# Sparse attention and expert layer: masks written to DRAM and read back, shift stores issued first, weights loaded by expert, exponentials 44 tiles behind the maxima

## The diff under test

Five things change, in the attention stage:

- The mask rows of heads 1 to 15 no longer go from `em` to `qa` in eight copies of 16 KB. One store writes `em` of a head to DRAM (`wide`), a head or more ahead, and two loads bring it into `qa`.
- SyncE issues the eight stores of a head's shift ahead of the loads for the head after next. Before, six operand loads and four mask copies stood ahead of them.
- The weights `gate` and `up`, before one load of 1920 KB each at heads 3 and 4, come as 128 KB per expert, one of each at every head from 1 on. The rows of `x` come in eight loads, at heads 4 to 11, instead of two. The waits count accordingly.
- The small loads for the two halo tokens are spread over heads 0 to 2.
- LAG goes from 48 to 44 steps, and the shift of a head is made at step 3 of the next one instead of step 5.

```diff
@@ -200,7 +200,7 @@
                 sp.wait_ge(expanded, 1)
-                load_masks(sp, qa, em, 0, 0, range(0, KCH // 2), mask_at[0][0])
+                load_masks(sp, qa, em, 0, 0, range(0, KCH // 2), mask_at[0])
                 sp.wait_ge(block_rows_in, 16 * 4)
@@ -582,7 +582,7 @@
-def attend(nc, t, scr, keep, att, early):
+def attend(nc, t, scr, keep, att, gu_w, w_in, xin, x_in):
@@ -603,7 +603,7 @@
         ALL = HEADS * TILES
-        LAG = TILES + 16
+        LAG = TILES + 12
         RINGS = 3
@@ -648,7 +648,8 @@
         shift_in = [[sem(f"shift_in{k}_{kc}") for kc in range(KCH)] for k in range(2)]
-        subtracted = sem("subtracted")
+        subtracted, wide_stored = sem("subtracted"), sem("wide_stored")
+        mask_in = [sem(f"mask_in{k}") for k in range(2)]
         s1_ready, s1_free = sem("s1_ready"), sem("s1_free")
@@ -660,12 +661,11 @@
         MAX_IN = 16 * 6
-        MASKS_IN = 16 * KCH
         EXP_IN = 16 * 6
...
-        SHIFT_AT = 5
+        SHIFT_AT = 3
         V_LAG = 2
@@ -728,6 +728,15 @@
+                def store_masks(h):
+                    sp.dma_start(scr["wide"][h].rearrange("c k r t -> (c k r) t"), em[:, h % EMS]).then_inc(wide_stored, 16)
+
+                def load_masks_of(h):
+                    sp.wait_ge(wide_stored, 16 * h)
+                    for c in range(QCH):
+                        sp.dma_start(qa[2 * HD:3 * HD, h % 2, :, c * CHUNK:(c + 1) * CHUNK],
+                                     scr["wide"][h, c].rearrange("k r t -> r k t")).then_inc(mask_in[h % 2], 16)
+
                 def store_shift(h):
@@ -736,44 +745,56 @@
-                def halo_rows():
-
-                    sp.wait_ge(out_stored, 16 * 3)
+                def halo_mask_rows(c):
+
                     per = NBLK // KCH
+                    if c == 0:
+                        sp.wait_ge(out_stored, 16 * 3)
                     for i in range(HALO):
-                        for c in range(KCH):
-                            at = c * HROWS + i * HEADS
-                            sp.dma_start(hmask[at:at + HEADS], scr["mask"][:, HALO_B, c * per:(c + 1) * per]).then_inc(rows_in, 16)
-
-                def halo_sums_in():
+                        at = c * HROWS + i * HEADS
+                        sp.dma_start(hmask[at:at + HEADS], scr["mask"][:, HALO_B, c * per:(c + 1) * per]).then_inc(rows_in, 16)
+
+                def halo_low_rows():
                     for i in range(HALO):
...
                         sp.dma_start(hlow[own_rows], scr["lowm"][:, HALO_B]).then_inc(rows_in, 16)
+
+                def halo_maxima_and_x():
                     sp.dma_start(hrow[:], scr["rm"].rearrange("(o n) b -> o n b", o=1)).then_inc(rows_in, 16)
...
-                load_masks(sp, qa, em, 0, 1, range(KCH), mask_at[0][1])
-                sp.wait_ge(expanded, 2)
-                for c in range(QCH):
-                    load_masks(sp, qa, em, 1, c, range(KCH), mask_at[1][c])
+                load_masks(sp, qa, em, 0, 1, range(KCH), mask_at[1])
+                for h in (1, 2):
+                    sp.wait_ge(expanded, h + 1)
+                    store_masks(h)
+                    if h == 1:
+                        load_masks_of(1)
                 for h in range(HEADS):
+                    store_shift(h)
                     if h + 2 < HEADS:
                         load_max(h + 2)
-                        sp.wait_ge(expanded, h + 3)
-                        load_masks(sp, qa, em, h + 2, 0, range(KCH), mask_at[h % 2][0])
-                    store_shift(h)
-                    if h + 2 < HEADS:
-                        load_masks(sp, qa, em, h + 2, 1, range(KCH), mask_at[h % 2][1])
+                        load_masks_of(h + 2)
                     if 1 <= h < HEADS - 1:
                         load_exp(h + 1)
-
+                    if h + 3 < HEADS:
+                        sp.wait_ge(expanded, h + 4)
+                        store_masks(h + 3)
+
+                    if h == 0:
+                        halo_mask_rows(0)
+                        halo_mask_rows(1)
                     if h == 1:
-                        halo_rows()
+                        halo_mask_rows(2)
+                        halo_low_rows()
                     if h == 2:
-                        halo_sums_in()
-                    if 3 <= h < 3 + len(early):
-                        dst, src, done = early[h - 3]
-                        sp.dma_start(dst, src).then_inc(done, 16)
+                        halo_mask_rows(3)
+                        halo_maxima_and_x()
+                    if h >= 1:
+                        sp.dma_start(gu_w[:, h - 1, 0], t["gate"][:, h - 1]).then_inc(w_in, 16)
+                        sp.dma_start(gu_w[:, h - 1, 1], t["up"][:, h - 1]).then_inc(w_in, 16)
+                    if 4 <= h < 4 + OWN_T // P:
+                        c, j = divmod(h - 4, CHUNK // P)
+                        sp.dma_start(xin[:, c, j], t["x"][ds((h - 4) * P, P)]).then_inc(x_in, 16)
@@ -1003,8 +1024,10 @@
                         pe.wait_ge(max_in[h % 2], (h // 2 + 1) * MAX_IN)
-                    if u % (TILES // QCH) == 0:
-                        pe.wait_ge(mask_at[h % 2][u // (TILES // QCH)], (h // 2 + 1) * MASKS_IN)
+                    if h == 0 and u % (TILES // QCH) == 0:
+                        pe.wait_ge(mask_at[u // (TILES // QCH)], 16 * KCH)
+                    if h and u == 0:
+                        pe.wait_ge(mask_in[h % 2], 16 * QCH * ((h + 1) // 2))
                     if w % 2 == 0:
@@ -1310,7 +1333,7 @@
                     if i == 0:
-                        act.wait_ge(w_in, 16 * 2)
+                        act.wait_ge(w_in, 16 * 2 * EXPERTS)
                     if i == EXPERTS:
@@ -1397,7 +1420,7 @@
-                    dve.wait_ge(x_in, 16 * QCH)
+                    dve.wait_ge(x_in, 16 * (OWN_T // P))
                     a = att[:, :, ch * TJ:(ch + 1) * TJ].rearrange("p h j d -> p j h d")
@@ -1704,6 +1727,7 @@
         "rm": dram("s_rm", [HEADS, NBLK]),
+        "wide": dram("s_wide", [HEADS, QCH, KCH, HD, CHUNK], F16),
     }
@@ -1758,13 +1782,11 @@
                 "max_in": [kept_sem(f"max_in{k}") for k in range(2)],
-                "mask_at": [[kept_sem(f"mask_at{k}_{c}") for c in range(QCH)] for k in range(2)],
+                "mask_at": [kept_sem(f"mask_at{c}") for c in range(QCH)],
                 "exp_in": [kept_sem(f"exp_in{k}") for k in range(2)],
...
             prepare(nc, t, scr, keep)
-            tokens = [t["x"][ds(ch * CHUNK, CHUNK)].rearrange("(j p) d -> p j d", p=P) for ch in range(QCH)]
-            attend(nc, t, scr, keep, att, ((gu_w[:, :, 0], t["gate"], w_in), (gu_w[:, :, 1], t["up"], w_in),
-                                           (xin[:, 0], tokens[0], x_in), (xin[:, 1], tokens[1], x_in)))
+            attend(nc, t, scr, keep, att, gu_w, w_in, xin, x_in)
         ffn(nc, t, att, xh, hmv, hflag, identity, out, gu_w, w_in, xin, x_in)
```

More of the change, by code:

```diff
@@ L321, in _ @@
                 act.wait_ge(expanded, 1)
-                load_masks(act, qa, em, 0, 0, range(KCH // 2, KCH), mask_at[0][0])
+                load_masks(act, qa, em, 0, 0, range(KCH // 2, KCH), mask_at[0])
                 act.wait_ge(scores_copied, 1)
```

## The computation

```python
x = X                                   # [4, 2048, 256], 16 heads of 16
# attention, each head: 64 x 64 blocks of 32 x 32 scores
low = einsum(block means of Q, block means of K) * SCALE
hi_mask = (low - row_max + band * 5000 >= its 256th largest value)
hi = (Q K^T) * SCALE in the chosen blocks
max_vals = row maxima of hi;  attn = exp(hi - max_vals)
hi_out, hi_norm = attn @ V, attn.sum(-1)
low_attn = exp(low - row_max - 10000 * hi_mask) * 32;  low_out, low_norm likewise
out = (hi_out * hi_corr + low_out * low_corr) / (hi_norm * hi_corr + low_norm * low_corr + 1e-6)
x = layernorm(x + out)
# feed-forward: 15 experts of 256 x 128 x 256, top 2 of 16, and a shared branch with a causal convolution
x = layernorm(x + shared + sum_e combine[:, e] * (silu(x Wg_e) * (x Wu_e)) Wd_e)
```

## The kernel as it stood

| | before |
|---|---|
| times of three runs, us | 626.11, 661.63, 667.62 (median 661.63) |
| the profiled execution: its time, its span | 630.54, 628.7 |
| spans of the eight cores | 617.2 to 628.7 |
| TensorE, busy of the span | 555.5 us, 88% |
| VectorE | 490.3 us, 78% |
| ScalarE | 402.0 us, 64% |
| GpSimd | 164.6 us, 26% |

### Profiler output for the unedited kernel

The page is one execution under the profiler, slowest core; times in us unless marked ns, Lnnn a source line. Parts: engine busy times, 40 slices in busy tenths (PEclk is TensorE's granted clock), DMA queues, the critical chain, the costliest instruction groups (busy, mean ns, idle before and its releaser), DMA issues. The chain is left out here.

```text
span 628.7 us, 12275 instructions; the slowest of 8 cores (617.2 to 628.7 us)
## 1 busy us (share of the span) xinstructions
PE 555.5 (88%) x4579; PEld 218.2 (35%) x4579; DVE 490.3 (78%) x835; ACT 402.0 (64%) x779; POOL 164.6 (26%) x224
## 2 busy tenths in 40 slices
PE   1877868899999889999999999999948899899993
PEld 0523541122223222322223232233214456466652
DVE  3488779989899887999899999994137886886555
ACT  1443110079888876999899999997867588342222
POOL 8233007201220120122012220111023676422221
PEclk9999885579999997999999999999989899999998
DMA  8422920223357484454433554420031000000000
GB/s 218 124 81 84 135 45 15 48 40 62 55 90 163 95 180 84 75 98 86 80 65 57 85 89 74 70 44 10 6 109 61 1 2 1 0 2 35 0 1 33
DMA packets 31872, 40.90 MB, mean 65 GB/s; under 512 B 8707, under 2 KB 22405, under 8 KB 31686
## 3 DMA queue, kind: packets, MB, share of 16 engines
q1 hardware_dynamic: 31174, 39.50, 30.9%
q10 hardware_dynamic: 640, 0.64, 0.5%
HBM read 31.05 MB, written 4.59 MB: 57 GB/s over the span
## 5 line engine op out<-in xcount | busy, mean ns | idle before, releaser
L888 DVE TENSOR_REDUCE mx<-s 128x1 f32<-128x1024 f32 x256 | 297.3, 1218 | 22.9 <-PE s L1010 21.1
L866 ACT ACTIVATE pt<-s 128x512 f32<-128x512 f32 x512 | 272.4, 600 | 42.0 <-PE s L1026 39.1
L1010 PE MATMUL s<-ka,qa 64*128 64x512 f16 x512 | 170.8, 411 | 6.6 <-DVE mx L888 3.3
L1026 PE MATMUL s<-qa,ka 64*128 64x512 f16 x512 | 162.7, 389 | 9.4 <-issue 7.7
L1052 PE MATMUL acc<-pt,v 128*32 128x256 f32 x2048 | 165.7, 396 | 0.8
L1026 PEld LDWEIGHTS s<-qa,ka 64*128 64x128 f16 x512 | 36.2, 93 | 116.1 <-ACT pt L866 81.2
L1052 PEld LDWEIGHTS acc<-pt,v 128*32 128x32 f32 x2048 | 41.1, 108 | 102.0 <-ACT pt L866 61.8
L795 POOL TENSOR_TENSOR mb<-mfull,down 128x8 f16<-128x8 f32 x16 | 3.2, 202 | 219.5 <-DVE mfull L892 219.5
L1345 ACT ACTIVATE sg<-gu 128x512 f32<-128x512 f32 x32 | 19.1, 597 | 60.2 <-PE gu L1628 59.0
L1282 POOL TENSOR_TENSOR h_lo<-hh,h_hi 128x512 f16<-128x512 f32 x32 | 37.1, 1160 | 71.4 <-ACT h_hi L1333 71.4
L1501 DVE TENSOR_TENSOR hh<-sg,gu 128x512 f32<-128x512 f32 x32 | 21.9, 686 | 37.3 <-issue 32.8
(11 more groups left out here) (268 smaller groups left out, 607.6 us busy)
## 6 DMA issues: line engine op xcount, KB each, us to landing
qa<-s_q SPq DMA_DIRECT2D x96, 128.0 KB, 3.9
ka<-s_k SPq DMA_DIRECT2D x96, 64.0 KB, 4.1
qa<-em SPq DMA_DIRECT2D x254, 16.0 KB, 1.8
gu_w<-in_xt SPq DMA_DIRECT2D x4, 512.0 KB, 8.9
s_k<-parts SPq DMA_DIRECT2D x8, 256.0 KB, 2.3
gu_w<-in_gate SPq DMA_DIRECT2D x1, 1920.0 KB, 13.2
gu_w<-in_up SPq DMA_DIRECT2D x1, 1920.0 KB, 13.1
down_w<-in_down SPq DMA_DIRECT2D x1, 1920.0 KB, 8.7
```

The costliest lines, as they stand in the source:

```text
L866: nc.scalar.activation(pt[:, tile % PTS], s2[:, entry % RINGS], ACT.Exp, scale=1.0 / SCORE_UNIT).then_inc(s2_free, 1)
L888: nc.vector.reduce_max(mx[:, h % TINY, tq, half:half + 1], s1[:, entry % 2].rearrange("p a k -> p (a k)"), AX_X).then_inc(s1_free, 1)
L1010: mm = nc.tensor.matmul(s1[:, entry % 2, w % 2], qa[0:ROWS, h % 2, kc, tq * P:(tq + 1) * P], ka[0:ROWS, h % 2, kc * CHUNK:(kc + 1) * CHUNK ...
L1026: nc.tensor.matmul(s2[:, entry % RINGS], ka[ROWS:P, h % 2, k * P:(k + 1) * P], qa[ROWS:P, h % 2, k // 4, c * CHUNK:(c + 1) * CHUNK], start ...
```

## Timing with the edit

The edit saved 1.7% of the run time.

| | before | changed |
|---|---|---|
| times of four runs each, us | 626.11, 627.25, 661.63, 667.62 | 615.83, 616.31, 619.02, 632.58 |
| median, us | 644.44 | 617.66 |
| the profiled execution: its time, its span | 630.54, 628.7 | 619.02, 617.2 |
| spans of the eight cores | 617.2 to 628.7, mean 623.7 | 611.9 to 617.2, mean 613.9 |
| idle time of VectorE before the maxima, profiled core | 22.9 us | 8.7 us |

The upper two times of before and the last of the changed kernel are from runs in which a die ran at a lower granted clock, and such runs are left out of this and every other ratio here. The ratio is 0.9825, 95% interval [0.9802, 0.9849]: 1.75%, or 11 us, faster. That is a real gain, and within 2%. The heads are numbered from 0 here, and the length of a head is the time from the completion of the maxima (`mfull`) of the head before to that of its own.

A forecast was written before the change was run, and what follows sets the result against it. VectorE's maxima set attention's pace, with losses where TensorE waits for shift rows. Terms -2.5 - 6 + 1 = -7.5 us, from the profiled execution's 630.5 and the fastest run's 626.1, gave 620 us, range 610 to 655.

The forecast's parts named there:

- within 2%: Whole kernel: the outcome class given chance 0.51, beside faster 0.35 and slower 0.14.
- TensorE's wait for the shift rows is what starves VectorE: Attention: TensorE, working in order, waits at a head's first exponential score for its shift rows; VectorE then starves.
- Four steps less in the tail bring at most 2.5 us: Attention's tail of exponentials alone: LAG shortens it by four steps of 0.62 us, 2.5 us at most.
- The large loads cost 6 us: Two 1920 KB loads held up shift stores; spread over 15 heads they should hold up none, 6 us back.
- The shift's slack of 1.7 us shrinks to nothing, with 1 us lost: Head starts: shift needed 2.5 us earlier, made 1.2 us earlier; slack about nothing, 1 us lost over the heads.
- Fewer issues and less traffic of small copies change no time by themselves: DMA issues and small copies in attention: fewer of them were claimed to change no time by themselves.
- The operand and mask loads, issued later, still land 1 us before need: Loads issued later in exchange for earlier shift stores: claimed still to land about 1 us before need.
- Should the shift land late in every head, 20 us are lost: Counter-case: shift half a microsecond late, or masks delaying first maxima; twelve to fifteen heads lose 1.5 us each, about 640 us.

## Afterwards

### Why the prediction was half right

The main cause of the 11 us: VectorE's maxima hardly pause any more at a head's first exponential score, as the shift rows (mask minus maximum) that TensorE waits for there reach `qa` in time, although they are now wanted four steps sooner. VectorE's idle time before the maxima fell from 22.9 to 8.7 us on the slowest cores, and in the mean over the cores the last maxima are complete 7.7 us sooner; the four steps less behind them bring another 2.3 us. Three parts of the change do this together:

- SyncE issues the shift stores ahead of the operand and mask loads, so no data stands ahead of them in the queue. With only the loads put first again, and the stores issued at the same moment in most heads (4.1 us after the maxima), a head's second store took 2.3 to 4.2 us to land instead of 1.7 to 2.5, and the kernel was 2.4% slower than before.
- Masks by three DMAs instead of eight make the list of SyncE's issues short enough to start with the shift. With only the eight copies put back the gain of 11 us was gone (626.60 and 628.91 us).
- The shift made at step 3 lets the list begin 4.1 us after the maxima instead of 5.4 to 7.5. With LAG 48 and step 5 put back together, 8 us of the gain were gone.

LAG 44 and step 3 alone made the kernel before 4.8% slower, the new order alone 1.15% slower, and splitting the large loads alone made it 0.33% faster. The masks' way through DRAM was not tried alone, nor the earlier shift. What was lost by taking out one part (26, 9 to 11 and 8 us) adds up to far more than 11 us, as the parts depend on each other; these are not shares of the gain.

What the prediction said, point by point:

- *TensorE's wait for the shift rows is what starves VectorE.* Right: the pauses went with the late stores.
- *Four steps less in the tail bring at most 2.5 us.* Right for the tail, 2.3 us in the traces. But LAG and the shift's step together were worth 8 us: with both put back the ratio to the kernel before was 0.9956 instead of 0.9825. The shift's step was counted only by the slack that it leaves the exponentials; it also starts everything that SyncE issues for a head sooner. With LAG 48 alone put back the ratio was 0.9908, so the earlier step is worth some 3 us of the 8.
- *The large loads cost 6 us.* As a cost of heads 5 and 6 this was near: they got 7.9 us back on the profiled cores, 5.0 us in the mean over the cores. As a term of the sum it was mis-sized: splitting the loads alone brought 2 us in all, in part because the added issues made other heads longer (head 3 went from 21.1 to 24.4 us on core 0), and putting them back whole in the changed kernel cost 4 us by the times and 0.6 us by the mean of the spans.
- *The shift's slack of 1.7 us shrinks to nothing, with 1 us lost.* Right in mechanism: the second shift store lands 6.5 us after the maxima and is used after 6.6. Lost was 0.03 us a head (19.79 against 19.76).
- *"Fewer issues and less traffic of small copies change no time by themselves."* This step failed: a term was put at nothing without a reason. In the kernel before, SyncE's 28 issues for a head took about 16 us of a head's 19.8, and near 20 with the eight halo loads of head 1; in the changed kernel it is 13. A 16-KB copy takes 0.6 us to issue, no less than a load of 128 KB (0.4 to 0.5 us). The eight mask copies put back cost 9 to 11 us.
- *The operand and mask loads, issued later, still land 1 us before need.* No pause at a head's first maxima shows in the timeline of the changed kernel, but this needs the shift at step 3: with LAG 48 and step 5 put back the first maxima waited 0.15 to 0.5 us in several heads. What was overlooked is the halo row `xh` in the same list: head 4 became 1 to 3 us longer.
- *Should the shift land late in every head, 20 us are lost.* The kernel with the loads first again paid this price, 26 us over the changed one.

The size forecast, 7.5 us, was two thirds of the 11 us, and "within 2%" came out, with 620 us against 615.8 to 619.0. That is in part luck: 6 us for the large loads were too much in the sum, nothing for the shorter list was too little, and the two errors offset each other. The pauses of heads 1, 3 and 9, where SyncE was 1 to 2 us late with the stores, were in no term.

The Trainium skill, "DMA: Bandwidth & Descriptors", section "Queues, rings and completion order", says that on each DMA engine the descriptors of one ring are consumed in order. The traces agree: with the same time of issue (4.1 us after the maxima), the first two stores landed after 3.9 us behind 704 KB of loads and after 1.8 us with none ahead. The same page, section "Issuing engines are not separate DMA queues", calls the time to issue a DMA "usually small relative to the DMA itself". Here the trace shows 0.6 us to issue a 16-KB copy that lands in 1.8 us, and with 28 issues or more a head, 16 of them such copies, the issue was a limit.

What stays open: the mean spans and the times differ by up to 3 us on what the whole loads cost in the changed kernel; why head 4 took 1 to 2 us longer with LAG 48 than with 44; and the spread of the halo loads was not tried by itself.

### What to carry to other kernels

Where one engine issues all transfers in a fixed order, write down for one period the issue time of its list and the moment at which each entry is wanted; if the list nearly fills the period (here 16 to 20 of 19.8 us), small entries have a price too. Put the transfer with the least slack first, so that neither issues nor data stand ahead of it, but only after shortening the list, since an entry that waits for a result holds back all behind it. And try a change of lag together with the order that it needs: each by itself can be slower where both are faster.

### What the runs showed of the hardware

- How long a load of 1920 KB delays small stores depends on how much later they are issued and on what is issued between. The stores after the load of `up` landed after at most 6.3 us when issued 10.3 us after it with ten other issues between, 10.5 us when issued 4.7 us after it with nothing between, and 2.8 us (cores 0 and 2) and 4.0 us (core 4) when issued 8.0 to 8.2 us after it with nothing between; without it 2.0 us.
- 704 KB of loads issued in the 3.9 us ahead of it doubled the landing of a 16-KB store, 3.9 us instead of 1.8.
- More DMA traffic did not mean a slower kernel: the DMA engines were busy 0.56 of the time between 114 and 420 us in the changed kernel, 0.45 before, and 0.44 in the slowest kernel, with LAG 44 and step 3 alone.
